# Experts on 256-slot tiles, rows gathered by a slot table, results added into the output in place

## The chip, the cores and the metric

One Trainium2 chip, one of its cores. The metric is the device time of one execution in microseconds, the median of several runs. One further execution is taken by the hardware profiler; its span runs from the first to the last recorded instruction.

## The reference

A small image tower on 16 images of 256 tokens with 192 features, in float32. Tokens come from patches along a Hilbert curve at three scales; then attention with random features (12 heads); then a mixture of 8 experts, two per token, beside a "spectrum" from a recurrence along each image's tokens. Cut to what matters here:

```python
h = tokens(x)
h = h + attention(layernorm(h))
x2 = layernorm(h)
a = -2.0 + clip(x2 @ v_w + v_b, -3, 3) - 1j
# bk_green_diag: d_t = a_t - 1/d_(t-1), forward and backward along the 256 tokens
G = 1.0 / (d + e - a)
topv, topi = top_k(softmax(x2 @ gate_w + gate_b), 2)   # scaled to sum 1
hid = gelu(x2 @ w1[e] + b1[e])                         # 192 -> 768
y = hid @ w2[e] + b2[e]                                # 768 -> 192
out = h + sum_e gate_e * y_e + bk_scale * (clip([G.real, G.imag], -10, 10) @ out_w + out_b)
```

## The kernel before

Four blocks run one after another on the five engines; each engine has its own instruction list, and semaphores order them. SP holds no arithmetic: its queue issues most DMAs.

*Tokens* (`tokens_block`): POOL gathers patches by 42 indirect DMAs; TensorE projects; `h_dram` receives the tokens.

*Attention* (`attention_block`): one software pipeline over the 16 images. The helper `sched` calls each engine's `emit(i, one, two, tail, choice)`: in step i, image i is normalised and projected (`one`), image i-1 is attended (`two`), image i-2 gets the residual and the second layernorm (`tail`: `project`, `norm2`), and then the gate picks two experts and a slot for each token (`choice`). `keep_rows` copies each normalised row twice into `rows` (192 features and the last 64 again, padded out for the transposes), `place` adds the destination and the gate, and POOL scatters four times 128 such rows of 1032 B into `xs_dram`: line 456. Every expert has a region of slots there. In the same steps a part of the experts' weights is loaded and split into a high part that the fast matmul format holds exactly and the remainder (w1h, w1l, w2s; lines 439 and 643); of W1's 192 input rows only the first 128.

*Experts* (`experts_block`): the set-up counts slots per expert, builds on VectorE a table of 71 tiles of 128 slots (`ex_i`, `row_i`; lines 1240 to 1259), and brings W1's last 64 rows through a two-deep buffer from SP over ScalarE to VectorE, expert by expert (line 1267). Then all engines loop over the tiles. For a tile SP loads the 128 rows (line 1019), TensorE turns them (1120, 1121), ScalarE and VectorE make a high and a low part (1197; 1287, 1288), TensorE multiplies them as the stationary side with W1's 768 columns in two halves of five matmuls of 384 columns (1134 to 1138), ScalarE takes one gelu of 128x768 (1205), TensorE turns the hidden layer in six transposes (1161), ScalarE and VectorE split it (1219, 1220; 1321, 1325), TensorE runs the second layer in six pairs of 384 and 192 columns and one bias matmul (1151 to 1153), ScalarE and VectorE scale by the gate (1214, 1317), and POOL scatters the 128 results into `y_dram` (1085). Each scatter waits for the one before. On VectorE four steps of the recurrence, a chain of three small operations each (1299, 1302, 1304), run beside each of the first 64 tiles. TensorE runs the second layer of tile i-1 after the first of tile i. After the last tile VectorE finishes the recurrence (1340 to 1352) and SP stores it.

*Output* (`output_block`): for each image SP loads h, the two result rows of each token and the recurrence's values; POOL and VectorE add them, TensorE multiplies the spectrum (1417), ScalarE's queue stores.

Of the kernel before, what the change touches and what calls it, by code (L numbers as in the profile page):

```python
# [37 lines left out]
REGION = B * T + P  # L38
NSLOT = NE * REGION + P
XW = D + EMB  # L40
ROW = XW + 2
NTILE = 2 * B * T // P + NE - 1
# [26 lines left out]
def tokens_block(nc, a, ident, h_dram):  # L69
# [3 lines left out]
    with ExitStack() as ctx:  # L73
# [20 lines left out]
        hs = sb("hs", [P, B, TJ, D])  # L94
        bank = [ctx.enter_context(nc.psum_tensor(f"tk{i}", [P, 512], F32)) for i in range(8)]
# [6 lines left out]
        h_out = sem("h_out")  # L102
        block = ctx.enter_context(nc.Block())
# [15 lines left out]
        def _(sp):  # L119
# [10 lines left out]
            sp.wait_ge(h_out, 16 * (B // 4))  # L130

        @block.gpsimd
        def _(pool):
# [3 lines left out]
                                    pattern=[[-1, P]], channel_multiplier=1).then_inc(const_ready, 1)  # L137
            pool.wait_ge(idx_in, 16)
# [7 lines left out]
            pool.wait_ge(const_ready, 2)  # L146
            nc.gpsimd.memset(top[EMB:P], 0.0).then_inc(zeros_ready, 1)
# [100 lines left out]
        @block.vector  # L248
        def _(dve):
            copy_out(dve, 0, lambda o, i: dve.tensor_copy(o, i),  # L250
                     lambda o, i, s: dve.tensor_scalar(o, i, s, None, ALU.add))
# [7 lines left out]
def expert_weights(nc, ctx):  # L259
    w = {n: ctx.enter_context(nc.sbuf_tensor("x_" + n, [P, UNITS, UF], F32R)) for n in ("w1h", "w1l")}  # L260
# [4 lines left out]
def attention_block(nc, a, keep, h_dram, h2_dram, xs_dram):  # L265

    ident, count, pot = keep["ident"], keep["count"], keep["pot"]
    w1h, w1l, w2s = (keep[n] for n in ("w1h", "w1l", "w2s"))
    with ExitStack() as ctx:
        sb = lambda n, s, d=F32: ctx.enter_context(nc.sbuf_tensor("a_" + n, s, d))  # L270
        raw_a, raw_c = sb("raw_a", [P, UF]), sb("raw_c", [P, UT, D])
# [11 lines left out]
        wqk_t = sb("wqk_t", [KH, 4, D + 1])  # L283
# [20 lines left out]
        masked = [sb(f"masked{i}", [P, GH, P]) for i in range(2)]  # L304
# [3 lines left out]
        h2 = sb("h2", [P, 2, TJ, D])  # L308
        stats2, mv2, rstd2 = sb("stats2", [P, TJ, 6]), sb("mv2", [P, TJ, 2]), sb("rstd2", [P, TJ])
        xn2 = sb("xn2", [P, TJ, D])  # L310
# [11 lines left out]
        dest = sb("dest", [P, TJ, 2])  # L322
        rows = sb("rows", [P, TJ, 2, ROW])
# [8 lines left out]
            chosen_ready slots_ready prefix_done rows_ready scattered h2_stored dve_step  # L332
# [1187 lines left out]
```

## Time and profile before

| what | us |
|---|---|
| median of 3 runs (1023.60 to 1025.12) | 1024.42 |
| the profiled execution's own time | 1023.46 |
| its span | 1021.5 |
| mean granted TensorE clock in it | 0.838 |
| tokens and attention, to the start of the experts block | 576 |
| experts' set-up, to the first matmul of the tiles | 36 |
| the 71 tiles | 345 |
| recurrence's end and the block change | 12 |
| output | 52.5 |

PE is TensorE's matmuls, PEld its weight loads, DVE is VectorE, ACT ScalarE, POOL GpSimd; a "q" behind a name is that engine's DMA queue. A row of a time-ordered list gives start, length, engine, line, operation and the tiles out<-in; the number in brackets is how long the engine sat idle before it and what ended that. Rows that group instructions give the count, busy time and the mean of one. A clock of 1.00 is 2.4 GHz, 0.50 is 1.2 GHz.

### The profile page before, as it was taken

Reading aid. Unit: us, or ns where it says so; the run is one execution under the profiler, and the core shown is the slowest. Engines: PE = TensorE matmul, PEld = TensorE weight load, DVE = VectorE, ACT = ScalarE, POOL = GpSimd, SP = SyncE. Lnnn points to the kernel's source line nnn. Section 1 sums busy time; section 2 is a strip of 40 time slices with the busy share of each in tenths; the row PEclk is TensorE's granted clock in tenths of the full one; section 3 lists DMA queues with packets and bytes.
Section 4 is the critical chain, followed back from the end, with each engine's and each line's share of the span. In section 5 each row is a group of like instructions: output and inputs, shape, how many; then the busy total and the mean of one; then the engine's idle time right before and its main releaser. Section 6 shows DMA issues by size and latency. Waiting matters only on the chain. (4 is left out here: it accounts for less than half of the span.)

```text
span 1021.5 us, 21957 instructions
## 1 busy us (share of the span) xinstructions
PE 812.9 (80%) x4612; PEld 679.0 (66%) x4613; DVE 620.7 (61%) x2662; ACT 358.6 (35%) x709; POOL 357.9 (35%) x694
## 2 busy tenths in 40 slices
PE   4644479999999999999982009999999999999355
PEld 3234256777777676767672008999999999999333
DVE  1022145677777777777665336888888888885433
ACT  1012133443333333333320244544544544544100
POOL 7712212233333333333313202433433433433233
PEclk9568589888888888888885559999999999999855
DMA  6103211111111111111001251111111111111087
GB/s 135 20 6 137 65 36 36 36 57 55 55 55 55 55 55 55 55 55 48 29 29 49 78 129 39 45 49 50 46 48 50 47 48 50 49 48 47 24 264 224
DMA packets 45660, 64.27 MB, mean 63 GB/s; under 512 B 8300, under 2 KB 38438, under 8 KB 45638
## 3 DMA queue, kind: packets, MB, share of 16 engines
q1 hardware_dynamic: 33013, 42.89, 14.3%
q0 software_dynamic: 8208, 17.92, 5.5%
q10 hardware_dynamic: 4416, 3.21, 1.0%
q8 instruction: 10, 0.16, 0.1%
q14 instruction: 13, 0.10, 0.0%
HBM read 37.81 MB, written 26.11 MB: 63 GB/s over the span
## 5 line engine op out<-in xcount | busy, mean ns | idle before, releaser
L1151 PE MATMUL e_yp<-x_w2s,e_hh 128*128 x426 | 133.1, 374 | 6.6 <-issue 2.2
L456 POOL DMA_INDIRECT xs_dram<-a_rows,a_slot x64 | 63.7, 995 | 205.0 <-DVE a_dest L913 190.4
L495 PE MATMUL a_s<-a_qb_t,a_kf_t 128*128 128x512 f32 x192 | 110.5, 705 | 0.0
L1152 PE MATMUL e_yp<-x_w2s,e_hl 128*128 x426 | 106.8, 251 | 0.0
L507 PEld LDWEIGHTS a_ab<-a_values,a_masked 128*128 128x128 f32 x768 | 95.4, 192 | 6.9 <-issue 5.5
L507 PE MATMUL a_ab<-a_values,a_masked 128*128 (+1 forms) x768 | 95.0, 256 | 0.6 <-DVE a_masked L743 0.6
L1151 PEld LDWEIGHTS e_yp<-x_w2s,e_hh 128*128 128x128 f32 x426 | 80.1, 188 | 21.1 <-issue 19.8
L647 ACT ACTIVATE a_feat<-a_feat 128x384 f32<-128x384 f32 x32 | 16.7, 523 | 195.8 <-DVE a_feat L735 195.8
L743 DVE TENSOR_TENSOR a_masked<-a_s,a_causal 128x512 f32<-128x512 f32 x96 | 64.8, 688 | 33.9 <-PE a_s L495 28.2
L654 ACT ACTIVATE a_qb_t<-a_r,a_eps_col 32x384 f32<-32x384 f32 x128 | 73.3, 573 | 28.9 <-PE a_r L529 27.5
L1085 POOL DMA_INDIRECT y_dram<-e_y,e_where x71 | 70.1, 988 | 37.6 <-issue 35.7
L1205 ACT ACTIVATE e_fbias<-e_hidden 128x768 f32<-128x768 f32 x71 | 57.7, 813 | 70.6 <-PE e_hidden L1138 69.7
L1152 PEld LDWEIGHTS e_yp<-x_w2s,e_hl 128*128 128x128 f32 x426 | 81.3, 191 | 0.0
L1214 ACT ACTIVATE e_fbias<-e_yp,e_slot_gate 128x192 f32<-128x192 f32 x71 | 29.9, 421 | 97.1 <-PE e_yp L1153 97.1
L495 PEld LDWEIGHTS a_s<-a_qb_t,a_kf_t 128*128 128x128 f32 x192 | 40.6, 230 | 30.1 <-issue 30.0
L1304 DVE SCALAR_TENSOR_TENSOR e_chain_state<-e_chain_state,e_size,e_next_a 48x2 f32<-48x2 f32 x256 | 54.9, 215 | 9.1
L1161 PE MATMUL e_ht<-ident,e_fbias 128*128 128x128 f32 x426 | 58.3, 273 | 0.6 <-ACT e_fbias L1205 0.6
L1321 DVE TENSOR_TENSOR e_hl<-e_ht,e_hh 128x512 fp32r<-128x512 f32 x71 | 49.1, 692 | 15.2 <-ACT e_hh L1219 13.8
L1134 PE MATMUL e_hidden<-x_w1h,e_xh 128*128 x142 | 55.7, 392 | 1.9 <-DVE e_xl L1288 1.8
L514 PE MATMUL a_r<-a_wqkv,a_xn_t 97*128 97x408 f32 (+1 forms) x128 | 54.9, 556 | 0.8 <-ACT a_xn_t L638 0.8
L1417 PE MATMUL o_spec<-o_w,o_gf 3*128 3x192 f32 x64 | 26.0, 561 | 34.7 <-DMA o_gf<-g_dram 34.5
L514 PEld LDWEIGHTS a_r<-a_wqkv,a_xn_t 97*128 97x128 f32 (+1 forms) x128 | 28.1, 220 | 32.7 <-issue 31.5
(250 smaller groups left out, 1890.0 us busy)
## 6 DMA issues: line engine op xcount, KB each, us to landing
e_x<-xs_dram SPq DMA_DIRECT2D x71, 129.0 KB
o_rows<-y_dram SPq DMA_DIRECT2D x16, 384.0 KB
a_raw_c<-in_ew SPq DMA_DIRECT2D x16, 288.0 KB, 3.0
h_dram<-t_hs SPq DMA_DIRECT2D x4, 768.0 KB, 4.2
a_hb<-h_dram SPq DMA_DIRECT2D x16, 192.0 KB, 2.7
a_raw_a<-in_ew SPq DMA_DIRECT2D x16, 192.0 KB, 2.5
h_dram<-a_h SPq DMA_DIRECT2D x16, 192.0 KB, 1.9
e_raw_w<-in_ew SPq DMA_DIRECT2D x16, 192.0 KB, 3.6
```

The lines of the kernel that those rows point to most:

```text
L456: pool.indirect_dma_start(out=xs_dram, in_=rows[:, j, k], in_offset=None, out_offset=bass.IndirectOffsetOnAxis(ap=slot[:, j, k:k + 1], axis=0)
L495: pe.matmul(S[j][:].rearrange("p h t -> p (h t)"), kf_t[:, g, j * P:(j + 1) * P], qb_t[:, g, j].rearrange("p h t -> p (h t)"), start=True, ...
L507: last = pe.matmul(AB[:, o + r * VW:o + (r + 1) * VW], masked[j][:, r], values[:, (i + 1) % 2, j, g * GH + r], start=j == 0, stop=True, sk ...
L514: last = pe.matmul(R[2 + j][:, 0:2 * H * HW], xn_t[0:KH + c, c, j * P:(j + 1) * P], wqkv[0:KH + c, c, 0:2 * H * HW], start=c == 0, stop=c ...
L654: last = act.activation(qb_t[own, :, j, r], q_t[own], ACT.Identity, bias=eps_col[own, 0:1])
L743: v.tensor_tensor(masked[n % 2][:], S[n % 2][:], causal[:].unsqueeze(1).broadcast_to([P, GH, P]), ALU.mult).then_inc(s["s_out"], 1)
L1085: pool.indirect_dma_start(out=y_dram, in_=y[:], in_offset=None, out_offset=bass.IndirectOffsetOnAxis(ap=where[:, 0:1], axis=0)).then_inc(s ...
L1134: pe.matmul(o, xh[:, 0], w(w1h), start=True, stop=False)
L1151: pe.matmul(Y[:, 0:2 * D], hh[:, f], w(f, 2 * D), start=f == 0, stop=False, skip_group_check=True)
L1152: pe.matmul(Y[:, 0:D], hl[:, f], w(f, D), start=False, stop=False, skip_group_check=True)
L1161: tr = pe.transpose(HT[:, f // 4, (f % 4) * P:(f % 4 + 1) * P], hid[:, f * P:(f + 1) * P], ident[:])
L1205: act.activation(hid[:].rearrange("p (n f) -> p n f", n=2), HID[:, :, 0:HALF], ACT.Gelu_apprx_tanh).then_inc(s["hid_ready"], 1)
```

## The change

Tiles hold 256 slots; 39 of them cover every case, where there were 71 of 128. What is scattered in attention is now an 8-byte entry (token, gate) per slot, into a table `tbl_dram` that the token stage has filled with pad entries; the normalised rows go once per image to `x2_dram`, the residual to the result itself. Three buffers are shared (h2 in hb, xn2 in att, wqk_t in masked), and two waits more guard them. All of W1 is split in attention (w1s too).

In the experts block SP loads a tile's table entries, POOL gathers its rows by two indirect DMAs, and two indirect DMAs that add in memory put the results on the token's row in the result. The first layer has W1 as the stationary side: VectorE copies the tile's expert into `w1` (three copies of 128x768 per tile, two tiles ahead), TensorE runs six groups of five matmuls of 256 columns, and the hidden layer comes out turned, with b1 added inside six gelus. The six transposes per tile are gone; b2 is added by a matmul. The recurrence is cut into 16 segments of 16 steps that are carried as 2x2 matrices side by side and joined later; it is done in tiles 0 to 18 (`chain_part`: two steps per tile in 1 to 8, the carries in 9, joining in 10 to 14, long operations over all tokens in 15 to 18). In tiles 22 to 37 the spectrum of one image per tile is multiplied and stored to `spec_dram`. At the end eight DMAs on POOL's queue add `spec_dram` to the result. The output block is gone; the result has 256 rows more, for the pads, that are cut off. Of the engines' loops only TensorE's is still rolled, for tiles 2 to 21.

The diff, cut to its core (in the experts block only the lines that come in):

```diff
-REGION = B * T + P
-NSLOT = NE * REGION + P
+TW = 2 * P
+REGION = B * T + TW
+NSLOT = NE * REGION + TW
 XW = D + EMB
-ROW = XW + 2
-NTILE = 2 * B * T // P + NE - 1
+NTILE = (2 * B * T + NE * (TW - 1)) // TW
...
+            sp.wait_ge(pads_ready, 3)
+            sp.dma_start(tbl_dram.rearrange("(p n) c -> p (n c)", p=P), pads[:].rearrange("p n c -> p (n c)")).then_inc(pads_out, 16)
+            sp.dma_start(x2_dram[B * T:].rearrange("(j p) c -> p j c", j=2), no_row[:].unsqueeze(1).broadcast_to([P, 2, XW])).then_inc(pads_out, 16)
...
                     sp.dma_start(raw_a[:], cut(a["ew1"][0:P])).then_inc(s["raw_in"], 16)
+                    for r in (0, EMB):
+                        sp.dma_start(raw_b[r:r + EMB], cut(a["ew1"][P:D])).then_inc(s["raw_in"], 16)
...
-                        sp.wait_ge(s["h2_ready"], i - 2)
+                        sp.wait_ge(s["h2_stored"], 16 * (i - 2))
+                        sp.wait_ge(s["xn2_ready"], i - 2)
                     sp.wait_ge(s["h_in"], 16 * (i + 1))
                     load_h(i + 1)
                 if tail:
                     wait_apart(sp, s["h2_ready"], i - 1)
-                    if not isinstance(i, int) or i >= 3:
-                        wait_apart(sp, s["h2_stored"], 16 * (i - 2))
-                    sp.dma_start(h2_dram[:, bass.ds(i - 2, 1)].rearrange("p b (j d) -> p (b j) d", j=TJ),
-                                 h2[:, i % 2]).then_inc(s["h2_stored"], 16)
+                    sp.dma_start(out_tokens[bass.ds(i - 2, 1)].rearrange("b p j d -> (b p) j d"),
+                                 hb[:, (i + 2) % 4]).then_inc(s["h2_stored"], 16)
+                    wait_apart(sp, s["xn2_ready"], i - 1)
+                    rows = x2_tokens[bass.ds(i - 2, 1)].rearrange("b p j d -> (b p) j d")
+                    sp.dma_start(rows[:, :, 0:D], xn2[:]).then_inc(s["x2_stored"], 16)
+                    sp.dma_start(rows[:, :, D:XW], xn2[:, :, P:D]).then_inc(s["x2_stored"], 16)
...
+                    g.tensor_tensor(u(w1s), raw_b[:], high_b[:].bitcast(F32), ALU.subtract).then_inc(s["low"], 1)
...
-                                out=xs_dram, in_=rows[:, j, k], in_offset=None,
+                                out=tbl_dram, in_=entry[:, j, k], in_offset=None,
...
+                    dve.wait_ge(s["xn2T_done"], i - 1)
+                    dve.wait_ge(s["x2_stored"], 32 * (i - 1))
...
-            def keep_rows(i):
-                if not isinstance(i, int) or i >= 3:
-                    dve.wait_ge(s["scattered"], 64 * (i - 2))
-                for k in range(2):
-                    v.tensor_copy(rows[:, :, k, 0:D], xn2[:]).then_inc(s["rows_x"], 1)
-                    v.tensor_copy(rows[:, :, k, D:XW], xn2[:, :, P:D]).then_inc(s["rows_x"], 1)
...
+            for i in range(NTILE):
+                at = sp.value_load(row_i[0:1, i:i + 1], min_val=0, max_val=NE * REGION)
+                if i >= 8:
+                    sp.wait_ge(s["y_out"], 32 * (i - 7))
+                sp.dma_start(tag[:, i % 8], tbl_dram[bass.ds(at, TW)].rearrange("(j p) c -> p j c", j=2)).then_inc(tag_in[i % 8], 16)
...
+            def gather(i):
+                pool.wait_ge(tag_in[i % 8], 16 * (i // 8 + 1))
+                if i >= 2:
+                    pool.wait_ge(s["x_turned"], i - 1)
+                for j in range(2):
+                    pool.indirect_dma_start(out=x[:, i % 2, j], out_offset=None, in_=x2_dram,
+                                            in_offset=bass.IndirectOffsetOnAxis(ap=tag[:, i % 8, j, 0:1].bitcast(U32), axis=0)
+                                            ).then_inc(x_in[i % 2], 16)
+            for i in range(4):
+                gather(i)
+            for i in range(NTILE):
+                if i + 4 < NTILE:
+                    gather(i + 4)
+                pool.wait_ge(s["y_ready"], 2 * (i + 1))
+                if i >= 1:
+                    pool.wait_ge(s["y_out"], 32 * i)
+                for j in range(2):
+                    pool.indirect_dma_start(out=out, in_=y[:, j], in_offset=None,
+                                            out_offset=bass.IndirectOffsetOnAxis(ap=tag[:, i % 8, j, 0:1].bitcast(U32), axis=0),
+                                            compute_op=ALU.add).then_inc(s["y_out"], 16)
+            pool.wait_ge(s["y_out"], 32 * NTILE)
+            for k in range(2):
+                pool.wait_ge(spec_out[k], 16 * (B // 2))
+            for k in range(0, 32, 4):
+                cut = slice(k * D, (k + 4) * D)
+                pool.dma_start(out_rows[:, cut], spec_rows[:, cut], accum_op=ALU.add).then_inc(s["added"], 16)
+            pool.wait_ge(s["added"], 16 * 8)
...
+            def turn(i, par, nth):
+                pe.wait_ge(x_in[par], 32 * (nth + 1))
...
+                for c in range(2):
+                    for j in range(2):
+                        last = pe.transpose(XT[:, c, j * P:(j + 1) * P], x[:, par, j, c * P:(c + 1) * P], ident[:])
+                last.then_inc(s["x_turned"], 1)
+            def first(i, par):
+                pe.wait_ge(s["staged"], 3 * (i + 1))
+                pe.wait_ge(s["x_high"], i + 1)
+                pe.wait_ge(s["x_low"], 2 * i + 2)
+                if not (isinstance(i, int) and i == 0):
+                    pe.wait_ge(s["hid_ready"], FT * i)
+                for f in range(FT):
+                    if f >= 4:
+                        pe.wait_ge(s["hid_ready"], FT * i + f - 3)
+                    o = HID[:, f % 4, f // 4]
+                    w = lambda n, k=P: w1[0:k, par, n, f * P:(f + 1) * P]
+                    pe.matmul(o, w(0), xh[:, 0], start=True, stop=False)
+                    pe.matmul(o, w(1), xh[:, 0], start=False, stop=False)
+                    pe.matmul(o, w(0), xl[:], start=False, stop=False)
+                    pe.matmul(o, w(2), xh[:, 1], start=False, stop=False)
+                    pe.matmul(o, w(2, EMB), xl1[:], start=False, stop=True).then_inc(s["hid_done"], 1)
...
+            def second(i):
+                e = pe.value_load(ex_i[0:1, bass.ds(i, 1)], min_val=0, max_val=NE - 1)
+                if not (isinstance(i, int) and i == 0):
+                    pe.wait_ge(s["y_ready"], 2 * i)
+                w = lambda f, n: w2s[:, bass.ds(e, 1), f, 0:n].rearrange("p e d -> p (e d)")
+                for f in range(FT):
+                    if f % 2 == 0:
+                        pe.wait_ge(s["hid_high"], 3 * i + f // 2 + 1)
+                        pe.wait_ge(s["hid_low"], 3 * i + f // 2 + 1)
+                    for j in range(2):
+                        c = slice(j * P, (j + 1) * P)
+                        pe.matmul(Y[:, j, 0:2 * D], hh[:, f, c], w(f, 2 * D), start=f == 0, stop=False, skip_group_check=True)
+                        last = pe.matmul(Y[:, j, 0:D], hl[:, f, c], w(f, D), start=False, stop=False, skip_group_check=True)
+                    if f % 2:
+                        last.then_inc(s["y_half"], 1)
+                for j in range(2):
+                    pe.matmul(Y[:, j, 0:D], two_rows[:], b2[:, bass.ds(e, 1)].rearrange("p e d -> p (e d)"), start=False, stop=True, skip_group_check=True).then_inc(s["y_done"], 1)
...
+                    turn(2 * m + par + 1, 1 - par, m + par)
+                    second(2 * m + par - 1)
...
+                        act.wait_ge(s["hid_low"], 3 * i)
+                    for f in range(FT):
+                        act.wait_ge(s["hid_done"], FT * i + f + 1)
+                        act.activation(hid[:, f], HID[:, f % 4, f // 4], ACT.Gelu_apprx_tanh,
+                                       bias=b1[:, bass.ds(e, 1), f]).then_inc(s["hid_ready"], 1)
+                    if not (isinstance(i, int) and i == NTILE - 1):
                         high(i + 1)
+                    for f in range(0, FT, 2):
+                        act.wait_ge(s["hid_ready"], FT * i + f + 2)
+                        if not (isinstance(i, int) and i == 0):
+                            act.wait_ge(s["y_half"], 3 * (i - 1) + f // 2 + 1)
+                        act.copy(hh[:, f:f + 2].rearrange("p f t -> p (f t)"), hid[:, f:f + 2].rearrange("p f t -> p (f t)")
+                                 ).then_inc(s["hid_high"], 1)
...
+                        act.wait_ge(s["y_done"], 2 * (i - 1) + j + 1)
+                        if j == 0 and i >= 2:
+                            act.wait_ge(s["y_out"], 32 * (i - 1))
+                        act.activation(y[:, j], Y[:, j, D:2 * D], ACT.Copy, scale=tag[:, (i - 1) % 8, j, 1:2]
+                                       ).then_inc(s["low_ready"], 1)
...
+            def stage(i):
+                if i >= 2:
+                    dve.wait_ge(s["hid_done"], FT * (i - 1))
+                e = dve.value_load(ex_i[0:1, i:i + 1], min_val=0, max_val=NE - 1)
+                for n, w in enumerate((w1h, w1l, w1s)):
+                    g.tensor_copy(w1[:, i % 2, n], w[:, bass.ds(e, 1)].rearrange("p e f -> p (e f)").bitcast(F32)).then_inc(s["staged"], 1)
...
+            def chain_part(i):
+                if i == 0:
+                    chain_setup()
+                if 1 <= i <= 8:
+                    chain_step(2 * i - 2)
...
+                if i < NTILE:
+                    for f in range(0, FT, 2):
+                        dve.wait_ge(s["hid_high"], 3 * i + f // 2 + 1)
+                        g.tensor_tensor(hl[:, f:f + 2].rearrange("p f t -> p (f t)"), hid[:, f:f + 2].rearrange("p f t -> p (f t)"),
+                                        hh[:, f:f + 2].rearrange("p f t -> p (f t)").bitcast(F32), ALU.subtract).then_inc(s["hid_low"], 1)
+                        if f == 0 and i + 1 < NTILE:
+                            low_x(i + 1)
+                if i > 0:
+                    for j in range(2):
+                        dve.wait_ge(s["low_ready"], 2 * (i - 1) + j + 1)
+                        g.scalar_tensor_tensor(out=y[:, j], in0=Y[:, j, 0:D], scalar=tag[:, (i - 1) % 8, j, 1:2], in1=y[:, j],
+                                               op0=ALU.mult, op1=ALU.add).then_inc(s["y_ready"], 1)
+                if i + 2 < NTILE:
+                    stage(i + 2)
+                chain_part(i)
...
-def output_block(nc, a, h2_dram, y_dram, g_dram, out):
...
-    out = nc.dram_tensor("result", (B, T, D), F32, kind="ExternalOutput").ap()
+    out = nc.dram_tensor("result", (B * T + TW, D), F32, kind="ExternalOutput").ap()
```

## Rows read from the trace of the kernel before

**Rows 1.** Stretches: busy us of PE, PEld, DVE, ACT, POOL; clock, DMA share, GB/s.

```profile
166.00:490.00 324.00, 306.91 (x1676) 240.96 (x1675) 232.03 (x905) 125.72 (x240) 111.11 (x131) 0.87 0.16 53
...
576.00:612.00 36.00, 1.49 (x5) 0.82 (x5) 17.75 (x40) 16.84 (x22) 5.10 (x18) 0.50 0.52 129
...
612.00:957.00 345.00, 337.32 (x2199) 318.66 (x2199) 262.35 (x1377) 166.71 (x354) 132.03 (x409) 0.99 0.16 47
...
969.00:1021.50 52.50, 26.02 (x64) 18.16 (x64) 20.03 (x33) 0.00 (x0) 16.85 (x16) 0.50 0.76 241
```

**Rows 2.** Time-ordered list, end of the attention block: start, length, engine, what ended idle time.

```profile
544.13 0.36 DVE L887 COPY a_rows<-a_xn 128x384 f32<-128x384 f32 x1 [1.85 <-DMA xs_dram<-a_rows,a_slot]
...
557.73 0.36 DVE L887 COPY a_rows<-a_xn 128x384 f32<-128x384 f32 x1 [4.90 <-DMA xs_dram<-a_rows,a_slot]
...
567.87 0.96 POOL L456 DMA_INDIRECT xs_dram<-a_rows,a_slot  x1 [0.30 <-issue]
...
576.25 0.10 POOL L1033 MEMSET e_zeros<- 128x1 f32 x1 [7.42 <-POOLq L269]
```

**Rows 3.** The same list, from the experts block's start to its first matmul.

```profile
583.39 0.19 DVE L1259 CAST e_row_i<-e_row_f 1x72 int32<-1x72 f32 x1
...
607.92 0.96 DVE L1267 TENSOR_TENSOR e_w1s<-e_raw_w,e_w1s 64x768 fp32r<-64x768 f32 x1 [2.02 <-ACT e_w1x L1185]
...
612.28 0.68 PE L1134 MATMUL e_hidden<-x_w1h,e_xh 128*128 x1 [1.81 <-DVE e_xl L1288]
```

**Rows 4.** One line over the whole span: the gelu, once a tile.

```profile
L1205 ACT ACTIVATE e_fbias<-e_hidden x71: 811/812/817, 615.9 to 950.1; 128x768 f32<-128x768 f32 x71
```

**Rows 5.** Time-ordered list, TensorE in one tile.

```profile
805.28 0.34 PE L1134 MATMUL e_hidden<-x_w1h,e_xh 128*128 x1
...
805.46 0.34 PE L1135 MATMUL e_hidden<-x_w1l,e_xh 128*128 x1
...
806.17 0.27 PE L1120 MATMUL e_xt<-ident,e_x 128*128 128x128 f32 x1
...
806.28 0.27 PE L1121 MATMUL e_xt<-ident,e_x 128*128 128x128 f32 x1
...
806.83 0.36 PE L1151 MATMUL e_yp<-x_w2s,e_hh 128*128 x1
...
808.27 0.28 PE L1153 MATMUL e_yp<-e_w1x,e_bias_rows 66*128 x1
```

**Rows 6.** Groups by line and shape, 620 to 860: busy, mean ns of one | idle before.

```profile
L1219 ACT CAST e_hh<-e_ht 128x512 fp32r<-128x512 f32 x50 | 29.4, 587 | 7.8 <-PE e_ht L1161 7.8
...
L1214 ACT ACTIVATE e_fbias<-e_yp,e_slot_gate 128x192 f32<-128x192 f32 x50 | 21.1, 421 | 66.8 <-PE e_yp L1153 66.8
...
L1321 DVE TENSOR_TENSOR e_hl<-e_ht,e_hh 128x512 fp32r<-128x512 f32 x50 | 34.6, 692 | 10.0 <-ACT e_hh L1219 9.0
...
L1325 DVE TENSOR_TENSOR e_hl<-e_ht,e_hh 128x256 fp32r<-128x256 f32 x50 | 20.7, 414 | 0.0
...
L1304 DVE SCALAR_TENSOR_TENSOR e_chain_state<-e_chain_state,e_size,e_next_a 48x2 f32<-48x2 f32 x200 | 42.9, 214 | 7.1
```

**Rows 7.** A list of TensorE's weight loads, and a group of VectorE copies.

```profile
480.26 0.97 PEld L507 LDWEIGHTS a_ab<-a_values,a_masked 128*128 128x128 f32 x8
...
L250 DVE COPY t_r<-t_g 128x1536 f32<-128x1536 f32 x1 | 1.0, 961 | 0.3 <-issue 0.3
```

**Rows 8.** One line over the whole span: the result's scatter, and its landing.

```profile
L1085 POOL DMA_INDIRECT y_dram<-e_y,e_where x71: 971/987/1053, 624.0 to 958.5; - x71
...
DMA to landing us min/median/max: 2.3/2.3/2.5
```

**Rows 9.** List and stretch after the last tile (columns as in 2 and 1).

```profile
957.36 0.42 DVE L1317 SCALAR_TENSOR_TENSOR e_y<-e_yp,e_slot_gate,e_fbias 128x192 f32<-128x192 f32 x1 [2.77 <-ACT e_fbias L1214]
...
961.21 1.74 DVE L1348 RECIPROCAL e_raw_w<-e_raw_w 16x256 f32<-16x256 f32 x1
...
980.00:1000.00 20.00, 9.24 (x23) 6.72 (x24) 7.47 (x12) 0.00 (x0) 6.24 (x6) 0.50 0.86 266
```

More of the change, by code:

```diff
@@ L1020, in _ @@
[L1020 to L1028 removed]
+            sp.dma_start(b1[:], a["eb1_t"]).then_inc(s["bias_in"], 16)
+            sp.wait_ge(s["consts"], 2)
+            for r in (0, 32):
+                sp.dma_start(raw_b2[r:r + 1], a["eb2"].unsqueeze(0)).then_inc(s["bias_in"], 16)
@@ L1104, in _ @@
+            pool.wait_ge(s["y_out"], 32 * NTILE)
[5 more added lines that the diff above has]
+            pool.wait_ge(s["added"], 16 * 8)
         @block.tensor
         def _(pe):
-            pe.wait_ge(s["ones_ready"], 2)
-            pe.matmul(MISC[:, 0:NE], ones[:], count[:], start=True, stop=True).then_inc(s["count_done"], 1)
@@ L1108, in _ @@
-            pe.transpose(XT[0:NT].rearrange("p a b -> p (a b)")[:, 0:P], pot[:].rearrange("p b j -> p (b j)"), ident[:]
-                         ).then_inc(s["pot_done"], 1)
-            pe.wait_ge(s["bias_low"], 2)
-            pe.wait_ge(s["w_low"], NE)
-            pe.wait_ge(s["bias_moved"], 32)
-            pe.wait_ge(s["rows_set"], 3)
+            pe.wait_ge(s["ones_ready"], 1)
+            pe.matmul(SPEC[:, 0:NE], ones, count[:], start=True, stop=True).then_inc(s["count_done"], 1)
+            pe.transpose(Y[0:NT, 0, 0:P], pot[:].rearrange("p b j -> p (b j)"), ident[:]).then_inc(s["pot_done"], 1)
@@ new lines, in spectrum @@
+            def spectrum(b):
+                pe.wait_ge(g_in[b % 2], 16 * (b // 2 + 1))
+                if b >= 1:
+                    pe.wait_ge(s["spec_copied"], b)
+                for j in range(TJ):
+                    last = pe.matmul(SPEC[:, j * D:(j + 1) * D], gf[:, b % 2, j * P:(j + 1) * P], w_spec[:], start=True, stop=True)
+                last.then_inc(s["spec_done"], 1)
+            turn(0, 0, 0)
+            first(0, 0)
+            turn(1, 1, 0)
+            first(1, 1)
+            turn(2, 0, 1)
@@ new lines, in _ @@
+            second(0)
+            with pe.Fori(1, SPEC0 // 2) as m:
+                for par in range(2):
+                    first(2 * m + par, par)
+                    turn(2 * m + par + 1, 1 - par, m + par)
+                    second(2 * m + par - 1)
+            for i in range(SPEC0, NTILE):
+                first(i, i % 2)
+                if i + 1 < NTILE:
+                    turn(i + 1, 1 - i % 2, (i + 1) // 2)
+                second(i - 1)
+                if spec_image(i) < B:
+                    spectrum(spec_image(i))
@@ L1193, in high, with emit @@
+            act.wait_ge(s["bias_in"], 48)
+            act.copy(b2, raw_b2).then_inc(s["b2_high"], 1)
+            act.wait_ge(s["table_ready"], 2)
             def high(i):
                 act.wait_ge(s["x_turned"], i + 1)
-                if not (isinstance(i, int) and i == 0):
-                    act.wait_ge(s["hid_done"], i)
                 act.copy(xh[:], XT[:]).then_inc(s["x_high"], 1)
             high(0)
-            def emit(i, front, back_, last):
+            def emit(i, front, back_):
@@ new lines, in chain_ratio @@
+            def chain_ratio():
+                now, before = run[:, 1:], run[:, 0:SL]
+                by_c = lambda t: t.rearrange("p c k s -> p k s c")
+                chain(g.tensor_tensor(by_c(prod), before, before, ALU.mult))
+                chain(g.tensor_tensor(inverse, prod[:, 0], prod[:, 1], ALU.add))
+                chain(g.reciprocal(inverse, inverse))
+                chain(g.tensor_tensor(by_c(prod), now, before, ALU.mult))
+                chain(g.tensor_tensor(ratio[:, 0], prod[:, 0], prod[:, 1], ALU.add))
+                chain(g.tensor_tensor(by_c(prod), now, before[:, :, :, ::-1], ALU.mult))
+                chain(g.tensor_tensor(ratio[:, 1], prod[:, 1], prod[:, 0], ALU.subtract))
+                chain(g.tensor_tensor(ratio, ratio, inverse.unsqueeze(1).broadcast_to([LANES, 2, SL, SEG]), ALU.mult))
```

707 lines of the change are left out of this document (259 added, 448 removed).

## The prediction

> **What bounds the kernel now.** I read the stretches of the span first (engine busy time by stage), then, in each stage, what ends the waits. In the attention steady state TensorE is busy 306.9 of 324 us; in the tile stage 337.3 of 345; in the set-up ahead of the tiles 1.5 of 36, and in the output stage 26 of 52.5, where the DMA engines are at a share of 0.76 [rows 1]. So there are two stages where only TensorE's work counts, and two, 88 us together, where TensorE waits for something else. The second view is the time-ordered list at the seams: VectorE's copies at the end of attention stand behind the row scatter (1.85 and 4.90 us idle), and 8.4 us lie between the start of POOL's last scatter and the next block's first instruction [rows 2]. In the set-up the tile table is ready at 583.39, but the last of eight W1 splits starts at 607.92 and the first matmul at 612.28 [rows 3]. The tiles run from 615.9 to 950.1 in 70 intervals: 4.774 us each [rows 4].
>
> **Tokens and attention.** The token stage gets one POOL iota, three VectorE fills and two loads ahead of the h stores; its pace is that of 42 POOL gathers, which the change leaves: 0. In attention each image gains one POOL subtraction, one ScalarE copy and four DMA issues on SP (two of W1's rows, two of xn2), and loses four VectorE copies. SP holds no arithmetic; a late load of raw_b would stop ScalarE's copy and with it the next image's chain, but a DMA lands some 2.3 us after its issue [rows 8] and an image takes about 25 (the 324 us hold 13). The two other engines are about a third busy (111 and 126 of 324 us) [rows 1]: 0, with bounds of -3 and +5 over the stage. The new waits (normalise on the xn2 stores, the hb reload on the result's) stand ahead of VectorE's and SP's queues, but on stores an image old. At the end the copies fall away, and with them 4.90 us of wait in full and 1.5 of the other [rows 2], since only the 4-value entries now wait for the scatter: -6.4. The next block starts at 569.85.
>
> **Set-up.** Removed: all of W1's loading and splitting, the pad rows, the bias rows. The path is now count, table, tag load, two gathers, transposes, xh, xl. The table took 7.1 us from the block's start [rows 2, 3]; it waits for one more POOL fill (+1.7) and drops a few copies: +8.0. The tag load is put at the 2.3 us that a scatter takes from issue to landing, plus handovers: +10.8. Two gathers of 0.99 with 0.3 between and a landing of 1.3 after issue [rows 8]: +14.7. Four transposes at half clock, xh 0.59, xl twice 0.41 [rows 6]: +16.7, against 36.0 before. First matmul of the tiles at 586.55, 25.7 us earlier than now. What is late next is the gather. Bounds: 14 to 21 us.
>
> **The tile.** A 384-column matmul takes 0.175 (805.28 to 805.46), a pair of 384 and 192 columns 0.288 (five pairs between 806.83 and 808.27), so 192 columns take 0.113, and one transpose 0.11 [rows 5]. No 256-column matmul exists. Weight loads back to back take at most 0.12 each (0.97 for eight [rows 7]), and a transpose, one load and its product, 0.11, which is the lower end; the straight line between 192 and 384 gives 0.134, the upper one; I take 0.125, between the two. TensorE for 256 slots: first layer 30 x 0.125 = 3.75, four transposes 0.44, second layer 12 x 0.288 = 3.46, two bias matmuls 0.22, and 0.3 for the expert number and handovers: 8.17. The six transposes of the hidden layer per 128 slots are gone, since W1 as stationary side leaves it already turned.
>
> Now the other engines. ScalarE: six gelus of 256 columns at some 0.40 (768 take 0.81, 512 take 0.59), xh 0.59, three high parts at 0.59, two low results at 0.4 [rows 4, 6]: 5.6 to 6.3. VectorE: three hl at 0.69, low_x and y four times 0.41, three staging copies of 768: the copies of 384 and 1536 elements took 0.36 and 0.96 [rows 2, 7], which puts 768 at 0.55; 5.4 in all, and 7.1 with the two recurrence steps of a tile (six operations of 0.21 and their waits [rows 6]). At one element per cycle a copy would be 0.95 [rows 3], and VectorE 8.3. POOL: four indirect DMAs, 5.1. So no engine stands above TensorE, but one loop does nearly: first layer 3.75, transposes 0.44, the expert number and two of the twelve quarter steps 1.45, then hh 0.59, hl 0.69, low_x 0.82 with five handovers of 0.15 before the next first layer may start: 8.5. Many of these inputs now come from SBUF, so I put the period between the two, at 8.35, bounds 7.9 (0.11 per matmul) and 8.95. Before, 256 slots cost 9.55; but 39 tiles of 256 hold 10% more slots than 71 of 128. This is why the stage gains little.
>
> The stage: 38 x 8.35 = 317.3; the last tile 11.8 (its first layer, then two second layers of 3.7 and the last handovers); the first tiles run at half clock (a first matmul of 0.68 at 612.28 against 0.34 later [rows 3, 5]) and with nothing to fill their waits: +6; the recurrence's long operations in tiles 9 and 15 to 18 (512- to 1024-element tensor operations and two reciprocals, of which one of 256 elements took 1.74 us [rows 9]) overflow VectorE's slack by about 1.3 in three tiles and 3.6 and 4.1 in two: +9, bounds 4 and 16; 16 spectrum products on TensorE, four instructions each, 26.0 us for 64 at half clock [rows 1], so 0.81 an image at full, of which 0.4 fills the loop's slack: +6.4. Sum 350.5: last y matmul at 937.05, y ready at 938.3, against 957.78 now (957.36 + 0.42 [rows 9]).
>
> **The end.** Removed: the recurrence's end on VectorE, two g stores, the block change and the output stage, together 63.7 us from 957.78 to the span's end. Added: the last two scatters 2.25 and their landing, about 2.15, to 942.7; then eight accumulating DMAs from DRAM to DRAM. No row shows one. The spectrum is 3.15 MB. In the middle of the output stage 266 GB/s went through at a share of 0.86 [rows 9], so 309 at full share. Counted as 3.15 MB, 10 us; as both operands read, 20; as all three passes, 31. I take the middle one, with 2.6 for start and landing: 965.3. At the end of the attention block the last scatter was issued at 567.87 + 0.96, landed 1.3 later, and 6.1 us passed before the next block's first instruction [rows 2]; I put the kernel's own end at the same: span 971.4. The profiled run took 1023.46, 1.96 more than its span and 1.0 less than the median of the runs: 973.4 by the one, 974 by the other.
>
> **The rivals.**
> (a) Slower: the accumulating scatter. Tile i's two scatters wait for tile i-1's, and ScalarE's first low result of tile i, with every gelu queued behind it, waits until they have landed. That loop is low and y 1.4, two issues 2.3, and the landing L behind them: 3.7 + L. A plain scatter landed 2.3 after its start, 1.3 behind its issue [rows 8], which makes the loop 5.0 and hides it. It decides from L = 4.65, and the whole change turns slower at a period of 9.7, L = 6.0; at L = 8 the period is 11.7, +127, 1100 us. For it: every row is read, added and written by its own small transfer. Against it: 256 rows are spread over 16 engines, and a second pass costs perhaps another 1 to 2 us. 0.09.
> (b) The dependency loop stays above TensorE: each handover 0.25, no gain from SBUF inputs: period 8.95, +23, 997 us. For it: the stage's first matmul waited 1.81 on xl [rows 3], and that wait now stands in every period. Against it: two thirds of the second layer run beside the loop's ScalarE and VectorE part. 0.14.
> (c) VectorE's staging copies and POOL's indirect DMAs hold each other up. They run side by side in 60% of a period (5.1 of 8.35), and if one waits for the other, VectorE gets up to 2 us longer: 7.1 + 2 is 0.8 above the period in 19 recurrence tiles, and nothing in the rest, which has 3 us to spare: +15 to +17, 991. The copies of attention that are twice as fast as tensor operations (0.36 for 384 elements) were never beside an indirect DMA, since they waited for its landing [rows 2]; the rows neither show nor exclude it. The Trainium skill, "SBUF — State Buffer", section "SBUF: two separate sides", says that a VectorE operation in such a fast mode and GpSimd share one port pair as an exclusive lock, and that the descriptors of GpSimd's DMAs stand still meanwhile; by it this rival holds, and it speaks against moving weights by VectorE copies. 0.14.
> (d) Better: matmuls at the weight-load rate, period 7.9 and an add of 10 us: -17 and -10, 947. 0.07.
> The change does not cut TensorE's work per padded slot by more than a tenth, so a gain on the tile stage itself is no part of the forecast.
>
> **How the numbers follow.** Forecast 974 (0.56, own range 954 to 992: period 8.1 to 8.6 is 10 either way, the add 10). From (d) and 5 us less than it to (b), (c) and a slow add together (974 + 23 + 17, the add hidden in no part of it), 942 to 1014 leaves out (a) and a few per cent at either end. A difference of 0.2%, 2 us, is what a measurement can tell from no change. Faster: all but (a) and a pile-up of (b), (c) and a slow add: 0.88; same 0.02; slower 0.10.
>
> **What would show it.** Attention's last scatter at about 561 and no copy waiting for it; first tile matmul 16 to 18 us behind its block's start; one first layer every 8.35 us, with TensorE over 90% busy; in tiles without recurrence VectorE idle about 3 us; plain gaps in tiles 9 and 15 to 18; from the last y to the end some 33 us, of which 20 at a high DMA share. ScalarE waiting for the result's scatter shows (a); TensorE waiting for low_x, (b); fast copies of more than 0.6 us or indirect issues of more than 1.2, (c). Most wrong would be a slow accumulate, which no row of this trace prices.

## The result: slower, and all of it in the tiles

The changed kernel takes 1068.03 us (median of 10 runs, 1059.55 to 1075.13) against 1023.92 for the kernel before: a ratio of 1.042, 95% interval 1.038 to 1.046. Forecast were 974 and a gain. The profiled execution took 1067.27 with a span of 1065.6.

The stretches of the profile after, cut at the block's start, the first matmul of the tiles, the last result matmul and the end (columns as in [rows 1]):

```profile
569.26:586.69 17.43, 1.91 (x8) 1.27 (x8) 8.36 (x25) 3.80 (x5) 9.58 (x17) 0.50 0.20 36
586.69:1036.10 449.41, 442.78 (x2400) 362.55 (x2400) 231.51 (x523) 228.32 (x466) 213.27 (x150) 0.91 0.27 46
1036.10:1065.60 29.50, 0.07 (x1) 0.00 (x0) 0.74 (x2) 0.73 (x2) 9.99 (x10) 0.54 0.65 114
```

They answer to the last three of [rows 1]. The set-up fell from 36 to 17.4 us (forecast 16.7). What lies behind the last result matmul fell from 64.6 (956.9 to the span's end) to 29.5 (forecast 34.4). The tiles were to take 350.5 and take 449.4: 99 us more, with TensorE busy in 443 of them. So no wait took the place of the removed ones; TensorE's own work was sized wrong. The list of TensorE in one tile (643.32 to 653.49, from one turning of x to the next) shows where. This is what answers to [rows 5]:

```profile
643.32 0.66 PE L1105 MATMUL e_xt<-ident,e_x 128*128 128x128 f32 x4
...
647.30 0.46 PE L1141 MATMUL e_yp<-e_shared,e_two_rows 64*128 x2
647.69 0.38 PE L1119 MATMUL e_hidden<-e_xh,e_w 128*128 128x256 f32 x1
...
651.56 0.38 PE L1119 MATMUL e_hidden<-e_xh,e_w 128*128 128x256 f32 x1
651.78 0.28 PE L1120 MATMUL e_hidden<-e_xh,e_w 128*128 128x256 f32 x1
651.89 0.28 PE L1121 MATMUL e_hidden<-e_xl,e_w 128*128 128x256 f32 x1
652.00 0.28 PE L1122 MATMUL e_hidden<-e_xh,e_w 128*128 128x256 f32 x1
652.21 0.38 PE L1123 MATMUL e_hidden<-e_xl,e_w 64*128 64x256 f32 x1
652.52 0.38 PE L1119 MATMUL e_hidden<-e_xh,e_w 128*128 128x256 f32 x1
...
653.49 0.66 PE L1105 MATMUL e_xt<-ident,e_x 128*128 128x128 f32 x4
```

The period is 10.17 us, forecast 8.35. Three of the five steps of a group are 0.11 to 0.12 apart. But the step from L1122 to L1123 takes 0.20, from L1123 to the next group 0.31, and the first step of the next group 0.22. A group of five costs 0.96 to 0.98; five of the even steps would be 0.57. What differs is the shape `64*128`: L1123 is a product over 64 rows between products over 128. In the kernel before the same product ran over 66 rows, since two bias rows were appended to it. It stood 0.175 from its neighbours like the rest (the next one is at 805.28, [rows 5]):

```profile
804.93 0.34 PE L1137 MATMUL e_hidden<-e_w1s,e_xh 128*128 x1
805.11 0.34 PE L1138 MATMUL e_hidden<-e_w1x,e_xl 66*128 x1
```

The weight loads of the changed kernel show where the time goes:

```profile
652.21 0.18 PEld L1123 LDWEIGHTS e_hidden<-e_xl,e_w 64*128 64x128 f32 x1
652.52 0.19 PEld L1119 LDWEIGHTS e_hidden<-e_xh,e_w 128*128 128x128 f32 x1
```

Both start together with their products (652.21 and 652.52), while a load between two 128-row products starts one step ahead of its product (L1121's load starts at 651.78, its product at 651.89). So at a change of rows, in either direction, the load is not hidden behind the product that runs.

### The profile page after: what moved, and what is told of

It is laid out like the page before. It is cut to its first block and busy times, and to the rows that moved or that the text cites. A ratio compares the mean times of both kernels' runs of the same rounds, so it can differ in the third digit from the quotient of the medians.

```text
span 1065.6 us, 17019 instructions
## 1 busy us (share of the span) xinstructions
PE 889.6 (83%) x4751; PEld 705.2 (66%) x4752; DVE 543.1 (51%) x1689; ACT 417.4 (39%) x821; POOL 450.7 (42%) x440
## 5 line engine op out<-in xcount | busy, mean ns | idle before, releaser
L1077 POOL DMA_INDIRECT result<-e_y,e_tag x78 | 133.5, 1712 | 132.2 <-DVE e_y L1402 120.3
L1395 DVE TENSOR_TENSOR e_hl<-e_hid,e_hh 128x512 fp32r<-128x512 f32 x117 | 80.2, 687 | 205.9 <-ACT e_hh L1201 203.5
L1193 ACT ACTIVATE e_hid<-e_hidden,e_b 128x256 f32<-128x256 f32 x234 | 109.7, 475 | 143.2 <-PE e_hidden L1123 136.2
L478 POOL DMA_INDIRECT tbl_dram<-a_entry,a_slot x64 | 63.6, 994 | 200.7 <-DVE a_token L926 163.3
L1065 POOL DMA_INDIRECT e_x<-x_dram,e_tag x78 | 87.9, 1127 | 112.0 <-PE e_xt L1105 93.2
L1119 PE MATMUL e_hidden<-e_xh,e_w 128*128 128x256 f32 x234 | 95.6, 409 | 6.4 <-DVE e_xl L1270 4.8
L1201 ACT CAST e_hh<-e_hid 128x512 fp32r<-128x512 f32 x117 | 72.4, 620 | 69.1 <-PE e_yp L1137 46.6
L1123 PE MATMUL e_hidden<-e_xl,e_w 64*128 64x256 f32 x234 | 95.4, 408 | 0.0
L672 ACT ACTIVATE a_feat<-a_feat 128x384 f32<-128x384 f32 x32 | 16.7, 523 | 180.7 <-DVE a_feat L760 180.7
L1119 PEld LDWEIGHTS e_hidden<-e_xh,e_w 128*128 128x128 f32 x234 | 46.5, 199 | 40.5 <-issue 16.5
L1121 PE MATMUL e_hidden<-e_xl,e_w 128*128 128x256 f32 x234 | 68.8, 294 | 0.0
L1120 PE MATMUL e_hidden<-e_xh,e_w 128*128 128x256 f32 x234 | 68.8, 294 | 0.0
L1122 PE MATMUL e_hidden<-e_xh,e_w 128*128 128x256 f32 x234 | 68.7, 294 | 0.0
```

The costliest lines, as they stand in the source:

```text
L1065: pool.indirect_dma_start(out=x[:, i % 2, j], out_offset=None, in_=x2_dram, in_offset=bass.IndirectOffsetOnAxis(ap=tag[:, i % 8, j, 0:1].b ...
L1077: pool.indirect_dma_start(out=out, in_=y[:, j], in_offset=None, out_offset=bass.IndirectOffsetOnAxis(ap=tag[:, i % 8, j, 0:1].bitcast(U32) ...
L1119: pe.matmul(o, w(0), xh[:, 0], start=True, stop=False)
L1120: pe.matmul(o, w(1), xh[:, 0], start=False, stop=False)
L1121: pe.matmul(o, w(0), xl[:], start=False, stop=False)
L1122: pe.matmul(o, w(2), xh[:, 1], start=False, stop=False)
```

## The experiments

Theory 1: a matmul over 64 rows between matmuls over 128 rows costs extra ahead of and behind it. Theory 2: the price lies in the end of each group, where a semaphore is raised and the PSUM region changes. Theory 3: it lies in reading the staged copy of W1.

### xl128: the same product over 128 rows

```diff
-        xl1 = sb("xl1", [EMB, TW], F32R)
+        xl1 = sb("xl1", [P, TW], F32R)
...
-                    pe.matmul(o, w(2, EMB), xl1[:], start=False, stop=True).then_inc(s["hid_done"], 1)
+                    pe.matmul(o, w(2), xl1[:], start=False, stop=True).then_inc(s["hid_done"], 1)
...
+            then(g.memset(xl1[EMB:P].bitcast(F32), 0.0))
...
```

> The changed kernel with one matmul of the first layer widened: the product of W1's last 64 rows with the low part of x (line 1123 of the changed kernel) runs over 128 rows, of which the upper 64 of the low part are zeros. Same result, same count of matmuls and columns. Theory 1 (a 64-row matmul between 128-row ones costs about 0.10 us more ahead of it and 0.20 behind it): a group of five matmuls falls from 0.98 to about 0.60, TensorE's period from 10.17 to about 8.0, so that the loop over ScalarE and VectorE may now hold it at 8.2 to 8.5; time 985 to 1005. Theory 2 (the price lies in the end of each group, its semaphore or the change of the PSUM region): the group stays at 0.98, the period at 10.17, time 1068. Theory 3 (it lies in reading the staged copy of W1, which VectorE rewrites meanwhile): as theory 2.

Measured: 960.53 us, ratio to the kernel before 0.937 (0.934 to 0.941). TensorE's list in xl128, a weight load, and the parts of one tile:

```profile
724.46 0.28 PE L1119 MATMUL e_hidden<-e_xh,e_w 128*128 128x256 f32 x1
724.57 0.28 PE L1120 MATMUL e_hidden<-e_xh,e_w 128*128 128x256 f32 x1
724.69 0.28 PE L1121 MATMUL e_hidden<-e_xl,e_w 128*128 128x256 f32 x1
724.81 0.28 PE L1122 MATMUL e_hidden<-e_xh,e_w 128*128 128x256 f32 x1
724.93 0.28 PE L1123 MATMUL e_hidden<-e_xl,e_w 128*128 128x256 f32 x1
725.04 0.28 PE L1119 MATMUL e_hidden<-e_xh,e_w 128*128 128x256 f32 x1
```

```profile
724.81 0.19 PEld L1123 LDWEIGHTS e_hidden<-e_xl,e_w 128*128 128x128 f32 x1
```

```profile
640.33 0.60 PE L1105 MATMUL e_xt<-ident,e_x 128*128 128x128 f32 x4
...
644.25 0.46 PE L1141 MATMUL e_yp<-e_shared,e_two_rows 64*128 x2
644.65 0.38 PE L1119 MATMUL e_hidden<-e_xh,e_w 128*128 128x256 f32 x1
...
648.16 0.60 PE L1105 MATMUL e_xt<-ident,e_x 128*128 128x128 f32 x4
```

The group takes 0.57 to 0.59, every step 0.11 to 0.12, and the load of L1123 starts 0.12 ahead of its product (724.93). The tile takes 7.83 up to tile 11 and some 7.96 from there. Theory 1 holds; 2 and 3 fall, because the group's end, its semaphore, its PSUM region and the staged weights are as they were. The time came out 25 us below the expected range: TensorE's sum alone holds the period, and most of the half clock went too (below). The stretch from first matmul to last result matmul:

```profile
588.60:929.00 340.40, 330.64 (x2400) 315.85 (x2400) 230.90 (x523) 217.60 (x466) 217.56 (x150) 0.98 0.36 61
```

340.4 us, in place of 449.4. Ahead of it xl128 is 1.9 us later, behind it 0.2 shorter: the difference of the spans, 107 us, lies in this stretch. One operand's rows are the only edit, with the one fill in the set-up that writes the zeros.

### pairs64: half as many changes

```diff
...
+                    if f % 2:
+                        parts = parts[::-1]
...
```

> The changed kernel with the five matmuls of every second group in reverse order, so that the 64-row ones of two neighbouring groups stand side by side: three changes between 128 and 64 rows and back per tile in place of six. Theory 1, the price per change: period 10.17 less 3 x 0.30 = 9.3, time about 1033. Theory 1b, the price per 64-row matmul wherever it stands: 10.17, 1068. Theory 2 (end of a group): 10.17, 1068, since the groups end as often as before.

Measured: 1008.87 us (one run), period 9.11. Three of six round trips fall away and 1.06 us with them: 0.35 each. The six 64-row products are all still there, so the price is one of going over and back, not of the product. The time fell further than expected (59 us, of which 38 x 1.06 = 40 are the period); most of the rest is half clock: the three pairs of long intervals named below (13.5 us) are gone, and it ends sooner at the stage's start.

### before64: the other way round

```diff
-                        mm = pe.matmul(o, xl1[:], w(w1x, EMB + 2), start=False, stop=True)
+                        mm = pe.matmul(o, xl1[0:EMB], w(w1x, EMB), start=False, stop=True)
```

> The kernel before with the same product cut from 66 rows to 64, in both halves of each tile. It leaves out the two rows that add b1, so b1 is missing from the result. Theory 1: two changes per tile at 0.30, period 4.774 to about 5.4, time about 1024 + 71 x 0.6 = 1067. Theories 2 and 3: nothing else moves, 4.774 and 1024.

Measured: 1056.74 us (one run), 10 below what theory 1 gave. The gelu's row, which answers to [rows 4], and TensorE's list over the end of a half tile:

```profile
L1205 ACT ACTIVATE e_fbias<-e_hidden x71: 810/812/812, 616.3 to 982.2; 128x768 f32<-128x768 f32 x71
```

```profile
804.91 0.34 PE L1136 MATMUL e_hidden<-x_w1h,e_xl 128*128 x1
805.09 0.34 PE L1137 MATMUL e_hidden<-e_w1s,e_xh 128*128 x1
805.36 0.44 PE L1138 MATMUL e_hidden<-e_w1x,e_xl 64*128 x1
805.73 0.33 PE L1120 MATMUL e_xt<-ident,e_x 128*128 128x128 f32 x1
```

70 intervals from 616.3 to 982.2 give 5.227 us, 0.45 more than before. Ahead of the 64-row product lie 0.27 in place of 0.175, behind it 0.37: 0.29 for going over and back, 0.58 for the two in a tile. Of this 0.45 reaches the period; where the rest went was not followed up. So in the kernel before, too, two rows fewer cost 34 us. This is the cleanest of the three, since no other instruction of the program differs.

### xl96: where it begins

> xl128 with the widened product over 96 rows in place of 128. If the price hangs on leaving the full 128 rows at all: a group of five at 0.98, time about 1068. If it hangs on 64 rows or fewer, as 66 rows in the kernel before cost nothing: a group at 0.585, period 7.83, time as xl128, 960.

Measured: 963.43 us (one run). The group takes 0.60, every step 0.12, and no step stands out:

```profile
642.27 0.28 PE L1123 MATMUL e_hidden<-e_xl,e_w 96*128 96x256 f32 x1
642.39 0.28 PE L1119 MATMUL e_hidden<-e_xh,e_w 128*128 128x256 f32 x1
```

With 66 and 64 rows in the kernel before, that puts the edge between 64 and 66 rows: it is not the full 128 rows that count.

The Trainium skill, "TensorEngine Tiling (Array Packing)", section "Tiling Modes", says under its key properties that a change of the tiling mode drains TensorE, and under "Performance Considerations" that a contraction of 64 or less is the case for a mode of 64 rows. The rows agree with it in where the edge lies and in that the price is per change. The page gives no price and does not say that a plain product over 64 rows changes the mode, and no row here shows the mode itself: that this is the rule behind the price is likely, not shown. The prediction did not have it.

### xl128_zero_b2: the bias matmuls

> xl128 with the two b2 matmuls per tile also over 128 rows: the stationary side is zeros and the other side the first 192 columns of W2, so the same columns go through and b2 is missing from the result. Theory 1: another change per tile falls away, TensorE's sum per tile less about 0.34 (0.57 now, two times 0.113 then); if TensorE holds the period in xl128 it falls by as much, 13 us in all; if the loop over ScalarE and VectorE holds it, nothing or a part. Theory 2: no difference from xl128.

Measured: 957.22 us (one run), which lies within the scatter of xl128's runs; the period is 7.65. Against the 7.83 of xl128's first tiles that is 0.18 per tile, half of what was expected. But the even steps of the first layer come at two paces: 0.113 in xl128's tiles of 7.83, 0.117 to 0.118 in its tiles of 7.96 and here. At the same pace the gain is 0.31, close to the 0.34 of theory 1, and TensorE's sum holds the period. The pair of bias matmuls is a change over and back as well. What sets the pace was not followed up. Of the 13 us only 3 show in the time: the first two intervals are 3 us longer, with more half clock in them (below), and in the spectrum tiles the gain is 0.17.

### plain_scatter: is the addition a bound?

> xl128 with the two result scatters of each tile writing in place of adding; what a token's row holds is then the last expert's result alone, without h and without the other expert. It prices the addition. Theory (TensorE holds the period, the addition is hidden): POOL's instruction falls from 1.62 to about 0.99, the scatter's landing by less than 1 us, the tile period stays at 7.83, the time within 3 us of xl128's. Rival (a) of the prediction (the addition bounds the loop over the result buffer): the period falls below 7.8.

POOL's scatter in the changed kernel and in plain_scatter (min, median, max in ns):

```profile
L1077 POOL DMA_INDIRECT result<-e_y,e_tag x78: 1560/1614/2621, 619.1 to 1039.6; - x78
```

```profile
L1077 POOL DMA_INDIRECT result<-e_y,e_tag x78: 958/1020/1997, 604.2 to 931.9; - x78
```

Measured: 959.58 us (one run), within the scatter of xl128's runs. The addition costs POOL 0.6 us per instruction and the kernel nothing: rival (a) of the prediction falls. One thing is left open: in the middle tiles the period of plain_scatter is 8.0 to 8.5, longer than 7.83; xl96 has 7.98 throughout, xl128 7.83 and then 7.96.

### spread and spread2: the recurrence's long operations

xl128 has one interval of 15.0 us. Its list shows VectorE's queue as the cause: the ratio's operations of tile 17 stand ahead of the low part of x.

```profile
737.19 1.75 DVE L1341 RECIPROCAL e_space<-e_space 48x256 f32<-48x256 f32 x1
...
744.28 0.58 PE L1119 MATMUL e_hidden<-e_xh,e_w 128*128 128x256 f32 x1 [4.37 <-DVE e_xl L1271]
```

> xl128 with the recurrence's last operations spread evenly: the joining of segments takes tiles 10 to 12 (five each) in place of 10 to 14, the long operations over all tokens tiles 13 to 19 in place of 15 to 18, each tile with 2 to 4 us of VectorE's time. Same operations, same result. Theory (VectorE's overflow in tiles 17 and 18 stops TensorE for about 7 us, once, and costs some half clock behind it): the interval of 15.0 us in xl128 falls to 8.5 or less, the sum by 6 to 9 us, time 952 to 955. Rival (the long interval is a wait for memory, the scatter into the result beside the g stores): the interval stays where the g values are stored, time 960.

Measured: 961.70 us, ratio 0.940 (0.938 to 0.942): nothing gained. The long interval is still there, 15.8 us, with another cause:

```profile
754.84 0.42 DVE L1371 TENSOR_SCALAR e_wide<-e_wide 16x512 f32<-16x512 f32 x1
...
755.29 0.83 ACTq L1215 DMA_DIRECT2D g_dram<-e_wide  x2
...
757.16 1.57 ACT L1193 ACTIVATE e_hid<-e_hidden,e_b 128x256 f32<-128x256 f32 x4 [7.64 <-issue]
...
757.68 0.58 PE L1119 MATMUL e_hidden<-e_xh,e_w 128*128 128x256 f32 x1 [6.53 <-ACT e_hid L1193]
```

ScalarE's list holds a wait for the g values at the start of tile 20, ahead of that tile's gelus. The last operation of the recurrence had moved to tile 19 and ended at 755.26; ScalarE stood still for 7.6 us and TensorE for 6.5 behind it. The rival named the right place, but not for the reason it gave, as the next run shows: the same spread, one tile earlier.

```diff
-                if 10 <= i <= 12:
-                    for n in range(5 * i - 50, 5 * i - 45):
+                if 10 <= i <= 11:
+                    for n in range(8 * i - 80, min(8 * i - 72, SEG - 1)):
...
-                if 15 <= i <= 19:
+                if 14 <= i <= 18:
```

> The spread run again with its last operation one tile earlier: the segments are joined in tiles 10 and 11, the long operations lie in tiles 12 to 18, so that the g values are ready before ScalarE's list comes to the wait for them at the start of tile 20. Same operations, same result. In the run before, TensorE waited 6.5 us for a gelu, and ScalarE for the g values. Theory (the long interval of xl128 is VectorE's queue in tile 17, that of the spread run ScalarE's wait): no interval above 8.9 before the spectrum tiles, time 951 to 955. Rival (storing the g values and waiting for them costs ScalarE some 7 us in any order): the long interval stays, time 960.

Measured: 951.19 us, ratio 0.930 (0.927 to 0.933), the longest interval ahead of the spectrum 8.3 once the first tiles are past (the first is 8.8). Both halves of the theory hold. This is the fastest version: the change as it stood, with one operand padded to 128 rows and the recurrence spread.

## Why the prediction was wrong

**The step that failed** is the sum of TensorE's work in a tile: "first layer 30 x 0.125 = 3.75" and "two bias matmuls 0.22". I priced by columns alone. The rows of every matmul stood in the diff (`w(2, EMB)` in place of `EMB + 2` rows), and no row of the kernel before showed a 64-row product between 128-row ones, so its cost should have been bounded from both sides as the columns were. By the lists above the first layer takes 5.80 (647.69 to 653.49) and the two bias products 0.39 (647.30 to 647.69). The rest of the sum was right: transposes and second layer take 3.98 (643.32 to 647.30) against 3.90. In xl128 the first layer takes 3.51 (644.65 to 648.16), the bias still 0.40 and the rest 3.92, together 7.83.

**The tile stage by terms** (449.4 measured, 350.5 forecast): 38 x (10.17 - 8.35) = 69; the spectrum 16 x 0.87 = 13.9 against 6.4; half clock in the spectrum tiles 3 x 4.5 = 13.5 (pairs of intervals of 13.8 and 12.7 among ones of 11.04). The recurrence's long operations, forecast at 9, cost 8 (15.93 + 12.48 - 2 x 10.17). That leaves 10. Some 4 of it lie at the stage's start, where half clock lasts until 615. The other 5.5 are the last tile: 17.3 from its first matmul at 1018.81 to the end, where 11.8 was put. Its first layer has the same changes of rows, its second layer waits 1.84 for y, and half clock sets in at 1031.7. Stretches of it (columns as in [rows 1], the clock the third from the end):

```profile
790.00:794.00 4.00, 1.98 (x10) 1.46 (x10) 3.97 (x9) 1.50 (x4) 0.21 (x1) 0.85 0.12 33
...
794.00:798.00 4.00, 4.00 (x14) 2.88 (x13) 3.80 (x9) 1.06 (x3) 3.49 (x2) 0.50 0.16 13
...
876.00:880.00 4.00, 4.00 (x13) 2.88 (x13) 0.00 (x0) 0.97 (x3) 1.58 (x1) 0.50 0.45 49
```

In xl128 full clock is there 20 us sooner:

```profile
590.00:594.00 4.00, 4.00 (x24) 4.00 (x24) 0.07 (x1) 2.00 (x5) 0.19 (x1) 0.62 0.12 35
594.00:598.00 4.00, 1.20 (x10) 0.99 (x10) 2.02 (x5) 2.87 (x6) 1.89 (x2) 1.00 0.11 33
```

In the changed kernel half clock begins at 792.8 behind 2 us in which TensorE was idle, but at 874.7, 912.3 and 994.2 with no idle time in the records. No run without 64-row products in the first layer has such a stretch, nor has pairs64. At the stage's start half clock lasts 29 us beyond the first tile matmul with six changes over and back in a tile's first layer (the changed kernel) and 18 with three (pairs64). In the kernel before it lasts 4 with none and 14 with two (before64). In xl128, plain_scatter and the spread run it lasts 4; xl96, xl128_zero_b2 and spread2 reach full clock as soon (5) but fall back for another 3 to 7 us from about 595, behind 2.8 us without work. So fewer changes of rows go with more full clock. That the changes cause the half clock is likely from these kernels, but what exactly the chip answers to was not shown.

**The period with that step mended** is 7.83 to 7.97, below the forecast 8.35 and at its lower bound of 7.9 (the sum at 0.11 per matmul is in fact 7.72). The loop over hh, hl and low_x that I put at 8.5 does not hold it: between 620 and 727 no TensorE row of xl128 has idle time ahead of it. So rival (b) falls as well.

**Attention and set-up** came out as forecast in sum. Rows that answer to [rows 2, 3]:

```profile
569.27 0.31 POOL L1042 MEMSET e_wide<- 128x256 f32 x1 [7.62 <-POOLq L283]
...
576.05 0.17 DVE L1259 CAST e_row_i<-e_row_f 1x39 int32<-1x39 f32 x1
...
583.97 0.71 PEld L1105 LDWEIGHTS e_xt<-ident,e_x 128*128 128x128 f32 x4 [12.35 <-issue]
...
586.69 0.55 PE L1119 MATMUL e_hidden<-e_xh,e_w 128*128 128x256 f32 x1 [1.60 <-DVE e_xl L1269]
```

The block starts at 569.27 (569.85 forecast), behind a last scatter at 560.68 (about 561). The first matmul comes at +17.4 (16.7). Two misses cancel on the way, which is luck: the table is ready at +7.0 (8.0), and from there to the first transpose at +14.7 it takes 1 us more than forecast. The attention stage between 166 and 490 is TensorE-bound as before (306.98 us busy against 306.91), so ScalarE's, POOL's and SP's added instructions cost nothing.

**The end** was 4.9 us shorter than forecast. The adding DMAs, which answer to the output stage in [rows 1, 9]:

```profile
1043.46 6.88 POOL L1085 DMA_DIRECT2D result<-spec_dram  x8 [2.28 <-DMA result<-e_y,e_tag]
...
1050.00:1060.00 10.00, 0.00 (x0) 0.00 (x0) 0.00 (x0) 0.00 (x0) 0.34 (x1) 0.50 1.08 207
...
1061.00:1062.00 1.00, 0.00 (x0) 0.00 (x0) 0.00 (x0) 0.00 (x0) 0.00 (x0) 0.50 0.20 34
```

They are issued from 1043.46, and the last, issued at 1047.2, lands 14.7 later: 18.5 us in all, with 207 GB/s and the engines full for most of it. 22.6 was taken, of which 20 for the transfer, between 10 and 31. Behind them lie 3.7 us, not 6.1; ahead of them stand 7.4, not 5.7.

**The spectrum** was priced right on TensorE, at 0.81 an image: four instructions take 0.84 (838.88 to 839.72). But half of it was to fill slack of the loop, and TensorE has none: the period grows by 0.87 there, and by 0.9 in xl128 (8.89 against 7.96).

**Rival (c)**, VectorE and POOL holding each other up, left TensorE's period alone: the staging copies take 0.55 in the middle and 0.92 at most. The sign set for it on POOL, issues above 1.2, is there (1.61), but it is the addition: without it they take 1.02. Something is left on POOL's side: five of xl128's 78 scatters take 2.05 to 2.63. Three of them run beside long operations of the recurrence, as the one below; two (at 746.28 and 757.59) run beside the staging copies, though others beside these take 1.63 (at 725.89).

```profile
719.63 1.29 DVE L1331 TENSOR_TENSOR e_wide<-e_space,e_coef 48x1088 f32<-48x1088 f32 x1
...
719.93 2.45 POOL L1077 DMA_INDIRECT result<-e_y,e_tag  x1 [0.30 <-issue]
```

Nothing was run that tells a lock from another cause, and POOL has the time.

## What to carry to other kernels

Price a matmul by its rows as well as its columns. One over 64 rows amid full ones cost 0.35 to 0.39 us each time in the changed kernel, over three times its own step; padded with zero rows to 96 or 128 it cost no more than the others, and where rows can't be added, put such products side by side. When work is spread over a loop, find the instruction that waits for its end, on every engine's list, before the last piece is put.

## What the runs showed of the hardware that was not expected

- The price of 64 rows: 0.09 ahead, 0.19 behind and 0.11 on the step after, with a weight load that starts only with its product. With the half clock that went with it, it is 107 us in this kernel. Its edge lies between 64 and 66 rows.
- More changes of rows went with longer half clock: after the first tile matmul it lasted 29 us with six in a tile's first layer, 18 with three, 14 with two, and 4 to 5 with none, in three of seven kernels with a second stretch of 3 to 7.
- A 256-column matmul takes 0.113 to 0.118, about what a weight load takes (at most 0.12, [rows 7]); the 192-column one took 0.113. Going from 256 to 192 columns saved next to nothing here.
- An adding scatter of 128 rows keeps POOL busy for 1.6 us where a plain one takes 1.0, and an addition from memory to memory ran at 207 GB/s.
